# Four conditioned transformer blocks: spread modulation products, scores one group ahead, head roots on ScalarE

**Profile.** One profiled execution on the slowest core, in us unless ns is written; L12 is line 12 of the kernel. 1 busy time (PEld: TensorE's weight loads), 2 busy tenths in 40 slices (PEclk: granted clock), 3 DMA queues, 4 the chain that ended last, 5 costly groups with the idle time before them and its releaser, 6 DMA issues.

```text
span 398.8 us, 7741 instructions; the slowest of 8 cores (392.4 to 398.8 us)
## 1 busy us (share of the span) xinstructions
PE 297.8 (75%) x2480; PEld 211.3 (53%) x2480; DVE 153.9 (39%) x435; ACT 119.8 (30%) x282; POOL 49.9 (13%) x71
## 2 busy tenths in 40 slices
PE   0795799915497597995988697995975798489447
PEld 0634664504385376454765575554853575267235
DVE  3622720114653535115364442024545453635221
ACT  1021021412035513136145332153344245304321
POOL 2465000092401101001010000000010000000000
PEclk9995655675599979569699797577898599759758
DMA  4765000000000000000000000000000000000000
GB/s 90 201 168 155 21 2 0 2 1 0 1 2 2 2 0 2 1 2 2 0 2 3 2 0 2 0 2 2 0 2 2 0 2 3 0 2 16 2 0 15
DMA packets 6277, 7.09 MB, mean 18 GB/s; under 512 B 1168, under 2 KB 5080, under 8 KB 6240
## 3 DMA queue, kind: packets, MB, share of 16 engines
q1 hardware_dynamic: 5696, 6.31, 6.0%
q10 hardware_dynamic: 544, 0.30, 0.4%
HBM read 6.31 MB, written 0.29 MB: 17 GB/s over the span
## 4 chain that ended last, share of the span: by engine, by line
PE 56%; DVE 17%; issue 13%; ACT 5%; POOL 4%; DMA 2%; DVEq 1%; SPq 0%; ACTq 0%; POOLq 0%
PE E_bank L895 8%; PE E_bank L1026 7%; PE S_bank L949 7%; PE E_bank L1027 6%; PE S_bank L971 5%; POOL hn_pow L369 3%; PE E_bank L915 3%; PE E_bank L986 3%; PE E_bank L926 3%; PE E_bank L916 3%; DVE max_pad L731 3%; DMA gain<-in_g 2%; DVE x L766 2%; DVE stats L633 2%; DVE gated L763 2%
## 5 line engine op out<-in xcount | busy, mean ns | idle before, releaser
L731 DVE TENSOR_REDUCE max_pad<-S_bank 128x4 f32<-128x512 f32 x64 | 40.5, 684 | 40.0 <-PE S_bank L949 40.0
L361 POOL TENSOR_TENSOR rstd<-var,neg_half 128x1 f32<-128x1 f32 x32 | 17.6, 550 | 294.8 <-DVE var L647 247.5
L500 ACT ACTIVATE probs<-S_bank 128x512 f32<-128x512 f32 x64 | 34.5, 597 | 47.9 <-PE S_bank L971 47.9
L532 ACT ACTIVATE gelu<-E_bank 128x512 f32<-128x512 f32 (+1 forms) x24 | 12.6, 524 | 89.1 <-PE E_bank L1027 89.1
L1026 PE MATMUL E_bank<-h2T,w_h 128*128 128x256 f32 (+1 forms) x80 | 33.8, 514 | 1.1 <-DVE h2T L669 1.1
L926 PE MATMUL E_bank<-ident,qk_pad 128*128 128x128 f32 x96 | 17.6, 328 | 18.7 <-DVE qk_pad L699 17.1
L903 PE MATMUL E_bank<-ident,normed 128*16 128x128 f32 x32 | 10.9, 348 | 27.3 <-DVE normed L659 18.1
L1027 PE MATMUL E_bank<-h2T_rem,w_h_rem 128*128 128x256 f32 (+1 forms) x80 | 30.2, 468 | 0.0
L949 PE MATMUL S_bank<-kT,qT 32*128 32x128 f32 x512 | 29.1, 361 | 1.4 <-DVE max_pad L731 1.0
L971 PE MATMUL S_bank<-qT,kT 32*128 32x128 f32 x512 | 25.5, 323 | 4.8 <-DVE qT L739 4.8
L949 PEld LDWEIGHTS S_bank<-kT,qT 32*128 32x128 f32 x512 | 24.8, 256 | 7.0 <-issue 7.0
(11 more groups left out here) (115 smaller groups left out, 444.9 us busy)
## 6 DMA issues: line engine op xcount, KB each, us to landing
w_h<-in_h_w SPq DMA_DIRECT2D x4, 504.0 KB
w_ada<-in_ada SPq DMA_DIRECT2D x4, 432.0 KB
w_f<-in_f_w SPq DMA_DIRECT2D x4, 288.0 KB
x<-in_x ACTq DMA_DIRECT2D x2, 144.0 KB, 3.0
w_o<-in_o_w SPq DMA_DIRECT2D x4, 72.0 KB
out_x<-x SPq DMA_DIRECT2D x4, 72.0 KB, 2.2
w_h_rem<-in_h_w SPq DMA_DIRECT2D x4, 66.9 KB
w_ada_rem<-in_ada SPq DMA_DIRECT2D x4, 57.4 KB
```

Of the source, the lines that this page charges most:

```text
L500: eng.activation(probs[b][:, j, :], S_bank[j][:, :], ACT.Exp, scale=float(HD) ** -0.5)\
L731: eng.tensor_reduce(max_pad[b][:, :].rearrange("p (c r) -> p c r", c=CH)[:, :, j * ROWS + MAX_ROW], S_bank[j][:, :].rearrange("p (c k) -> ...
```

**Timings so far.**

| what | value |
|---|---|
| time, median of 3 | 399.23 us |
| the profiled execution's own time | 400.39 us |
| its span on the slowest core | 398.8 us |
| spans of the 8 cores | 392.4 to 398.8 us |
| mean granted TensorE clock of that core | 0.772 |
| TensorE busy | 297.8 us, 75% of the span |
| VectorE, ScalarE, GpSimd busy | 153.9, 119.8, 49.9 us |
| chain that ended last, by engine | PE 56%, DVE 17%, issue 13%, ACT 5%, POOL 4% |
| first scores of group 0 start | 38.80 us |
| first rows of group 0's second norm are flipped | 105.31 us |
| GpSimd power of the head roots | 4 times, 21.7 us in all, on the chain at 28.98 and 85.93 us for 5.44 us each |

**Task.**

```python
mod = silu(c) @ ada_w + ada_b                     # c: (sequences, 144), six rows of 144 for each sequence
shift_a, scale_a, gate_a, shift_f, scale_f, gate_f = split(mod, 6)      # layer 0: gates go through tanh
h = norm(x) * (1 + scale_a) + shift_a
q, k, v = split_heads(h @ qkv_w + qkv_b)          # 16 heads of 9
q, k = rms(q), rms(k)                             # layer 0 alone: each head over its 9 numbers
o = softmax(q @ k.T * 9 ** -0.5) @ v              # layers 0 to 2 over the 128 tokens, layer 3 over the 16 heads
x = x + gate_a * (o @ proj_w + proj_b)
h = norm(x) * (1 + scale_f) + shift_f
x = x + gate_f * (gelu(h @ fc1_w + fc1_b) @ fc2_w + fc2_b)              # hidden size 576
```

**Modification.**

- The gates and shifts of layers 1 to 3 are drawn in smaller parts over the slots: all shifts of layer 1 and two of its gates early in group 0's slot, and from then on two gates at the end of a slot and one norm's shifts in the middle of it. The remainder rows of their weights are padded with zeros to 128 rows.
- `scores(N, 0)` of the next group is drawn at the end of a slot, between the two flips of the second norm, with its four maxima on VectorE among the last steps of that norm.
- The head roots are exp(-0.5 ln(s)) on ScalarE, followed by one Newton step (three operations) on VectorE. Layer 0's gates are copied first and go through tanh later, in two operations.
- The first loads are cut by columns and put in another order; the gains are loaded from ScalarE's queue; the condition and the first norm are interleaved on VectorE.
- TensorE begins with 32 transposes of the identity, which nothing reads.

```diff
+WARM_UP = 32
...
-    "VX0": 0, "VX1": 1, "T20": 3, "T21": 2, "SH": 2, "GA0": 3, "GA1": 2, "GA2": 3, "GA3": 2,
+    "VX0": 0, "VX1": 1, "T20": 3, "T21": 2,
+    "SH00": 2, "SH01": 3, "SH10": 0, "SH11": 1, "SH20": 0, "SH21": 0, "SH30": 0, "SH31": 0,
+    "GA00": 2, "GA01": 3, "GA02": 2, "GA03": 3, "GA10": 2, "GA11": 0, "GA12": 0, "GA13": 1,
+    "GA20": 0, "GA21": 1, "GA22": 0, "GA23": 1, "GA30": 0, "GA31": 1, "GA32": 0, "GA33": 1,
 }
+
+
+SLOT_SHIFTS = {1: (2, 0), 2: (2, 1), 3: (3, 0), 4: (3, 1)}
+SLOT_GATES = {0: ((1, 2), (1, 3)), 1: ((2, 0), (2, 1)), 2: ((2, 2), (2, 3)), 3: ((3, 0), (3, 1)), 4: ((3, 2), (3, 3))}
...
-        w_ada_rem = [sb(f"w_ada_rem{l}", [REM + 1, 6 * DIM]) for l in range(LAYERS)]
+        w_ada_rem = [sb(f"w_ada_rem{l}", [128, 6 * DIM]) for l in range(LAYERS)]
...
+            def load_ada(l, part=0):
+                cols = slice(0, 6 * DIM) if l else (slice(0, 2 * DIM), slice(2 * DIM, 6 * DIM))[part]
+                done = setup["ada_rest" if part else f"ada{l}"]
+                eng.dma_start(w_ada[l][:, cols], t[f"ada{l}"][0:128, cols]).then_inc(done, 16)
+                if l == 0:
+                    eng.wait_ge(setup["ada_rows_clear"], 1)
+                else:
+                    eng.wait_ge(setup["rows_clear"], 2 * l - 1)
+                eng.dma_start(w_ada_rem[l][0:REM + 1, cols], t[f"ada{l}"][128:DIM + 1, cols]).then_inc(done, 16)
+
+            def load_main(l, part):
                 if l:
-                    eng.wait_ge(setup["rows_clear"], l)
+                    eng.wait_ge(setup["rows_clear"], 2 * l)
                 else:
                     eng.wait_ge(setup["first_rows_clear"], 1)
-                eng.dma_start(w_h[l][:, :], t[f"h_w{l}"][0:128, :]).then_inc(setup[f"w_main{l}"], 16)
-                eng.dma_start(w_h_rem[l][0:REM + 1, :], t[f"h_w{l}"][128:DIM + 1, :]).then_inc(setup[f"w_main{l}"], 16)
+                cols = (slice(0, W_F1), slice(W_F1, W_COLS))[part]
+                done = setup[("w_main", "w_up")[part] + str(l)]
+                eng.dma_start(w_h[l][:, cols], t[f"h_w{l}"][0:128, cols]).then_inc(done, 16)
+                eng.dma_start(w_h_rem[l][0:REM + 1, cols], t[f"h_w{l}"][128:DIM + 1, cols]).then_inc(done, 16)
...
             load_c()
-            load_ada(0)
-            load_gains()
-            load_main(0)
+            load_ada(0, 0)
+            load_main(0, 0)
+            load_ada(0, 1)
+            load_ada(1)
             load_late(0)
-            load_ada(1)
-            load_main(1)
-            load_late(1)
-            load_ada(2)
-            load_main(2)
-            load_late(2)
-            load_ada(3)
-            load_main(3)
-            load_late(3)
+            load_main(0, 1)
+            for l in range(1, LAYERS):
+                if l > 1:
+                    load_ada(l)
+                load_main(l, 0)
+                load_late(l)
+                load_main(l, 1)
...
+                    eng.memset(w_ada_rem[l][:, :], 0.0).then_inc(setup["rows_clear"], 1)
...
-            def head_roots(g, b):
-                if not normed_heads(g):
-                    return
-                need(eng, "hn_floor", g, b)
-                need(eng, "hn_rs", g - 1, b)
-                eng.tensor_tensor(hn_pow[:, b, :], hn_floor[:, b, :], neg_half[:, :], ALU.pow).then_inc(S["hn_pow"], 1)
...
-            def keep_gates(l):
-                if l >= LAYERS:
-                    return
-                for s in range(SEQS):
-                    eng.wait_ge(setup["gates_done"], l * SEQS + s + 1)
-                    eng.activation(gates[:, l, s, :], bank_of(f"GA{s}")[:, 0:2 * DIM], ACT.Copy if l else ACT.Tanh)\
-                       .then_inc(setup["gates_kept"], 1)
+            def keep_gates(l, s):
+                eng.wait_ge(setup["gates_done"], l * SEQS + s + 1)
+                eng.activation(gates[:, l, s, :], bank_of(f"GA{l}{s}")[:, 0:2 * DIM], ACT.Copy).then_inc(setup["gates_kept"], 1)
+
+            def bend_gates():
+
+                eng.wait_ge(setup["gates_kept"], SEQS)
+                for at in range(0, SEQS, GB):
+                    eng.activation(gates[:, 0, at:at + GB, :], gates[:, 0, at:at + GB, :], ACT.Tanh)\
+                       .then_inc(setup["gates_bent"], 1)
...
+            def guess_roots(g, b):
+                if not normed_heads(g):
+                    return
+                need(eng, "hn_floor", g, b)
+                need(eng, "hn_guess", g - 1, b)
+                eng.activation(hn_log[:, b, :], hn_floor[:, b, :], ACT.Ln).then_inc(S["hn_log"], 1)
+                need(eng, "hn_log", g, b)
+                need(eng, "hn_root", g - 1, b)
+                eng.activation(hn_guess[:, b, :], hn_log[:, b, :], ACT.Exp, scale=-0.5).then_inc(S["hn_guess"], 1)
...
-            load_x()
+            load_x((0,))
+            load_gains()
+            load_x((1,))
             c_exps()
             modulated(0, 0)
             for b in range(GB):
                 square_heads(0, b)
-                pad_heads(0, b)
                 values(0, b)
-            keep_gates(0)
+            for b in range(GB):
+                guess_roots(0, b)
+            for s in range(SEQS):
+                keep_gates(0, s)
             for b in range(GB):
                 queries(0, b)
             first_use("exp_table", 0, ACT.Exp)
...
                 gelus(P, (0, 1, 2))
                 if g:
                     first_use("exp_table", g, ACT.Exp)
+                else:
+                    keep_gates(1, 0)
                 exponentials(g, 0, (0, 1, 2, 3))
-                if g % 2 == 0:
-                    keep_gates(g // 2 + 1)
+                if g == 0:
+                    keep_gates(1, 1)
                 exponentials(g, 1, (0,))
                 copy_o(g, 0)
                 modulated(N, 0)
...
                     square_heads(N, b)
                     pad_heads(N, b)
                     values(N, b)
+                for b in range(GB):
+                    guess_roots(N, b)
+                if g == 0:
+                    bend_gates()
                 copy_o(g, 1)
                 queries(N, 0)
                 mixed_values(N, 0)
                 copy_oT(g, 1)
                 queries(N, 1)
                 mixed_values(N, 1)
+                modulated(g, 1)
+                for l, s in SLOT_GATES.get(g, ()):
+                    keep_gates(l, s)
                 first_use("gelu_table", g, GELU[layer_of(g)])
-                modulated(g, 1)
             gelus(NG - 1, range(FP))
...
+                need(eng, "hn_guess", g, b)
+                floor, guess, step = hn_floor[:, b, :], hn_guess[:, b, :], hn_step[:, b, :, :]
+                eng.tensor_tensor(step[:, 0, :], guess, guess, ALU.mult).then_inc(S["hn_step"], 1)
+                need(eng, "hn_step", g, 2 * b)
+                eng.scalar_tensor_tensor(out=step[:, 1, :], in0=step[:, 0, :], scalar=-0.5, in1=floor,
+                                         op0=ALU.mult, op1=ALU.mult).then_inc(S["hn_step"], 1)
+                need(eng, "hn_step", g, 2 * b + 1)
+                eng.scalar_tensor_tensor(out=hn_root[:, b, :], in0=step[:, 1, :], scalar=1.5, in1=guess,
+                                         op0=ALU.add, op1=ALU.mult).then_inc(S["hn_root"], 1)
+                need(eng, "hn_root", g, b)
                 need(eng, f"pad_ready{b}", g - 1, 1)
                 if g == 0:
                     eng.wait_ge(setup["picks"], 3)
                     eng.wait_ge(setup["pads"], 2 * GB)
-                eng.tensor_tensor(hn_rs[:, b, :], hn_pow[:, b, :], hn_gain[:, :], ALU.mult).then_inc(S["hn_rs"], 1)
+                eng.tensor_tensor(hn_rs[:, b, :], hn_root[:, b, :], hn_gain[:, :], ALU.mult).then_inc(S["hn_rs"], 1)
...
             first_clears()
+            statistics(0, 0, 0)
             silus()
-            for b in range(GB):
-                statistics(0, 0, b)
+            statistics(0, 0, 1)
+            normalise(0, 0, 0)
+            normalise(0, 0, 1)
             picks()
-            for b in range(GB):
-                normalise(0, 0, b)
+            keep_mods(0, 0)
+            modulated(0, 0)
             clear_pads()
             head_gains()
-            keep_mods(0)
-            modulated(0, 0)
+            keep_mods(0, 1)
             for b in range(GB):
                 head_sums(0, b)
             for b in range(GB):
...
             for b in range(GB):
                 keys(0, b)
             same_tokens()
+            maxima_of(0, 0, (0, 1, 2, 3))
             for g in range(NG):
                 P, N = g - 1, g + 1
-                maxima_of(g, 0, (0, 1, 2, 3))
                 maxima_of(g, 1, (0, 1))
                 shift_queries(g, 0)
                 maxima_of(g, 1, (2, 3))
+                if g == 0:
+                    keep_mods(1, 0)
+                    keep_mods(1, 1)
                 residual(P, 1, 0)
                 statistics(N, 0, 0)
                 residual(P, 1, 1)
                 statistics(N, 0, 1)
```

(153 more changed lines are left out.)

8 lines of the change are left out of this document (removed).

**Predicted.** The prediction took TensorE to set the pace, with short chains over VectorE and GpSimd between its parts. Gains of 15 + 1.5 + 11 + 9 + 2 = 38.5 us gave 361 us, range 344 to 378 us.

**After the run.** Run time went down by 19.1%.

The changed kernel takes 322.25 us, the median of 4 runs (321.81 to 323.08), against 399.23 us beside it: 0.809 of the time, 95% interval 0.8045 to 0.8135. In some executions the cores of one die show a lower granted clock and take longer; where such a run would lengthen a median, the median is given without it (beside the changed kernel, without one of 413.48 us).

A forecast was written before the change was run, and what follows sets the result against it.

The forecast's parts named there:

- slots 1 to 4: Slots 1 to 4, with modulation spread: some 38.5 us each, 154 instead of 169 us, 15 us gained.
- slot 0: Slot 0: the block becomes spread and one 5.44 us power goes; 11 us off its 66.5 us.
- the set-up: Before slot 0: 4 us from the wait for the gains and 5 us from replacing two powers in a row.
- the slots behind: Slots 5 to 7: 0.5 us gained each, 1.5 us together.
- a clock that stays full longer: Whole kernel: a busier TensorE array may hold the full clock longer, 2 us gained.
- the price of a slot that holds half a layer's modulation: Spread modulation: half a layer's costs some 7 us a slot, less what falls into TensorE's idle time.
- Idle time before the last flip: TensorE idles up to 6.0 us before a slot's flips, about 4 us awaiting the second norm; gates fill the rest.
- The head roots: Set-up: two powers become about 5 us of ScalarE and VectorE, 5 us gained; slot 0: one 5.44 us power becomes some 2 us.
- Drawing scores ahead: End of a slot: drawing 2.26 us of scores ahead gains only about 0.5 us by itself.
- the gains loaded elsewhere: Set-up: the 8.21 us wait for the gains no longer stands before the modulation, 4 us gained.
- The way to a slower end: Gates and maxima hold the MLP's start by 5 us in all eight slots, with more half clock: 404 us; slower 0.03.

**Why the prediction was wrong in its size.**

The forecast was 361 us; the kernel took 322.25 us, 77.0 us less than before. The direction was right, and so were most places of the gain; the prices of the two largest were far too low. By stretch of the traces, forecast against measured gain: slots 1 to 4 15 us against 42.8 us, slot 0 11 us against 26.5 us, the set-up 9 us against 6.4 us, the slots behind 1.5 us against 1.6 us, and 2 us for a clock that stays full longer.

**The main cause: the modulation no longer stands as one block.** With shifts and gates put back as blocks in slots 0, 2 and 4, on the banks of before, and all else of the change kept, the kernel took 361.71 us: the spread with its banks is worth 39.5 us. In slots 1 and 2 it shows as 79.18 us against 62.94 us, 9.8 us of it busy time with the same products and 6.4 us idle time. The step that failed was the price of a slot that holds half a layer's modulation: some 7 us, less what falls into idle time, so 38.5 us a slot. That price was about half of what the whole block had cost, and the block's gates had run at half clock. Measured, slots 1 to 4 took 32.0 us each. Spread, two sequences' gates cost 2.14 us instead of half of 10.05 us. The shifts take 1.4 us a slot and start at once, where the block had first waited 2.19 us for its PSUM bank; no run took the new banks alone, so how much of the 39.5 us they are is open. The MLP behind the gates starts at full clock, 0.67 us for its first pair of products instead of 1.15 us. The granted clock over slots 1 and 2 was 1.00, against 0.82 before.

**Not foreseen: the rows of zeros.** The prediction gave no price to the padding of the remainder weights to 128 rows, unless in the 2 us for a busier array. The padding alone in the kernel before gave 375.30 us, 24.2 us less; taken out of the changed kernel it cost 17.4 us (339.61 us). The two traces show two effects. One is pace: at the same half clock a pair of gate products starts 1.25 us after the one before it when every other pair has 17 rows, and 0.96 us after it when all have 128; in the second case the next weight load begins while the pair before still runs. The other is the granted clock: with 17 rows it stayed at 0.50 through all 10.05 us of a block's gates with TensorE busy throughout, and in the set-up of the changed kernel without padding it fell from 1.00 to 0.51 with TensorE busy throughout; with 128 rows it came back to full within 6 us in the one place and never fell in the other. So a busy engine was not enough. Whether the empty rows count for the clock, or the loads that stand between the products, no run separates, and the two effects have no price apart over the whole kernel.

**Idle time before the last flip: the right place, too low a price.** The gates put between the next scores and the last flip of a slot were expected to fill idle time there, and did. Moved to the middle of the slot, still two at a time but on other banks, they made the kernel 332.14 us, 9.9 us more: 1.95 us of idle time came back there and the MLP behind it ran at half clock for its first products. So the time saved was more than the time filled. Those 9.9 us are part of the 39.5 us. The Trainium skill, "TensorE: Matmul & The Clock Gate", section "A second HAM failure mode: psum-queue depth-cycling", describes frequent short idles between groups of products that make the clock swing between its levels; the trace of this run agrees: with 1.95 us idle the same pair took 1.06 us, without it 0.59 us.

**The head roots: right mechanism, half the size.** The roots on ScalarE and VectorE in place of GpSimd's powers were to give about 5 us in the set-up and about 3.4 us in slot 0 (a power of 5.44 us less some 2 us). With the powers back on GpSimd the kernel took 342.29 us, 20.0 us more. In slot 0 too there were two powers in a row, 10.83 us from 80.53 us on; the chain of waits of the kernel before names the first one only for 0.83 us and calls 4.51 us of it "issue", and the forecast read only the second. Of the 20.0 us, 6.8 us lie before the first scores and 8.9 us in slot 0; the other 4.3 us are not explained.

**Drawing scores ahead: about as forecast.** The prediction had about 0.5 us a slot. With the scores back at the start of their slot the kernel took 327.00 us, 4.7 us more, 0.6 us for each of eight slots.

**The set-up: hardly a gain besides the roots.** The forecast had 4 us for the gains loaded elsewhere and 5 us for the roots; the first scores came 6.4 us earlier. With the roots undone and the new loads and the 32 idle transposes kept, they started at 39.22 us, as late as before (38.80 us). The new order of loads did bring the first projections forward, from 18.68 to 16.70 us, but it was lost one step later. VectorE's list now has the second norm's shifts ahead of the head sums:

```profile
24.25 0.16 DVE L822 COPY mod_main<-E_bank 128x4 f32<-128x4 f32 x1 [3.94 <-PE E_bank L939]
24.65 0.62 DVE L711 TENSOR_REDUCE hn_sum<-hn_sq 128x32 f32<-128x288 f32 x1
```

VectorE waits 3.94 us for those shifts, and the first head sum starts at 24.65 us, against 22.51 us before. No run changed that order. The slowest core is also the one that gained least: over the eight cores the first scores start at 26.6 to 32.3 us, before at 37.4 to 39.4 us. What the loads and the transposes did alone is open.

**The way to a slower end** supposed that gates and maxima hold up the MLP by 5 us in every slot. From the last flip's end the MLP waits 1.22 us for its input (h2T), with the gates in front of that flip and without them.

The four undone parts, 39.5, 20.0, 17.4 and 4.7 us, sum to 81.6 us, more than the 77.0 us of the whole: they share the clock, and each is worth less or more as the others stand.

**What to carry to other kernels.**

Read the granted clock of the stretch before pricing a product that is to be moved: the four gates cost 10.05 us where they stood and 4.3 us where they went, and what follows them changes as well. Where TensorE's list has a wait of about 2 us that repeats, small independent products can be worth more inside it than their own length. Where products over few rows alternate with products over 128, try padding them with zeros: the loads here took no longer (0.50 us for two), the products followed each other faster, and the clock held better. Where a chain shows "issue" directly ahead of a long operation, look at that engine's timeline: the operation may stand there twice. And when a load is brought forward, follow its gain step by step, as another instruction of the same engine's list can take it back.

**What the runs showed of the hardware that was not expected.**

A normalising step on VectorE took 5.41 us in the set-up of the changed kernel, beside 0.29 us for the same step just before. VectorE's and GpSimd's timelines:

```profile
8.65 0.29 DVE L692 TENSOR_SCALAR normed<-x,rstd 128x144 f32<-128x144 f32 x1
9.49 5.41 DVE L692 TENSOR_SCALAR normed<-x,rstd 128x144 f32<-128x144 f32 x1 [0.55 <-POOL rstd L375]
```

```profile
9.33 0.82 POOL L337 MEMSET w_ada_rem<- 128x864 f32 x1
...
14.50 0.31 POOL L352 MEMSET gelu<- 128x256 f32 x1
```

It ends at 14.90 us, when GpSimd's eight clears end (14.81 us), and in slot 0 the same step takes 2.60 us beside four other clears. The Trainium skill, "SBUF — State Buffer", section "Who interferes with whom", says that a VectorE instruction in a two-port mode, which this kind can enter, and GpSimd share a pair of ports, held for a whole instruction, so that the other blocks. The trace agrees that the step is held, but here it was held through a whole row of clears. It isn't always so: in the set-up of the kernel before, the step took 1.32 us from 11.69 us on and ended while clears ran on to 14.85 us. That it was the ports was not tried by itself. The step stands on the chain of waits of the set-up, and the first flips follow it at 15.05 us.
